# Four graph convolutions on one core: edge counts moved behind the first product, half of head 2 as a plain product, the last convolution's sum in two parts

## The chip, the cores and the metric

The kernel runs on one core of a Trainium2 chip. The metric is device microseconds of one execution, lower is better. Before the change the median of three runs is 456.34 us (456.27 to 457.62). The engines are named PE (TensorE matmul), PEld (TensorE weight load), DVE (VectorE), ACT (ScalarE), POOL (GpSimd) and SP (SyncE, which issues nearly all loads).

## What is computed

128 nodes with 768 features, 2048 edges with three relations. Four layers follow one another, each `x = layernorm(x + layer(x))`. Layer 0 is a graph attention network with 8 heads (the stretch called heads below), layer 1 a message network, layer 2 another attention network, layer 3 two relational convolutions. The first and the last matter here:

```python
def gat_conv(x, src, dst, W, a_src, a_dst, b, heads, out_ch):   # layer 0, heads = 8
    h = (x @ W).reshape(n, heads, out_ch)
    e = leaky_relu(alpha_src[src] + alpha_dst[dst], 0.2)
    p = exp(e - segment_max(e, dst)[dst])
    alpha = p / segment_sum(p, dst)[dst]
    return segment_sum(h[src] * alpha, dst) + b
def rgat_conv(x, W, q, k, b, src, dst, etype, ...):             # layer 3, twice
    xr = einsum('nd,rdf->rnf', x, W)                            # r = 0, 1, 2
    alpha = leaky_relu(xr[etype, dst] @ q + xr[etype, src] @ k, 0.2)
    e = exp(alpha - segment_max(alpha, dst)[dst])
    a = e / (segment_sum(e, dst)[dst] + 1e-16)
    return segment_sum(a * xr[etype, src], dst) + b
```

## The kernel before, in words

Edges are turned into dense 128 x 128 tables: `count_edges` (PE) multiplies one-hot rows that DVE makes (lines L1429, L1430) into the number of edges between each pair of nodes and relation, `cnt3`; DVE's `edge_counts` (L1376 to L1381) copies it out and derives `far3`, `cnt` and `far` (1e30 where there is no edge). Attention is then: scores for all pairs, a row minimum of the negated scores, an exponential, a multiplication by the counts.

All weights come through eight buffers `raw`, in the fixed order of SP's program: a chunk is 1152 KB, and its load is issued when PE has finished with the chunk eight places ahead of it (semaphore `used`). For head i of layer 0, `L0W1[i, a]` (a = 0, 1) are the two halves over the input features of the head's first weight, `L0W2[i, a]` those of its second, which comes two heads later.

A product `x @ chunk` is done in one of two ways. A plain one (`dense`, L432 and L440) multiplies in fp32; each matmul shows as two records in the trace. A split one (`split_half`, L453 to L455) needs both operands in two fp32r parts: ACT copies the high part of each half chunk (`hi`, L971), DVE subtracts it for the low part (`lo`, L1267), and PE does three short passes. The list `SPLIT` names the half chunks that are split, in order. Heads 0 and 1 are plain, heads 2 to 7 split.

Every engine works through its own list in written order. PE's for head g reads: `w1(g, 0)`, `turn(g-1)` (transposes the weights of the head before, L529, after DVE's `weights(g-1)`, L1303 to L1308), `w1(g, 1)`, `aggregate_T(g-1)` (L536), `w2(g-2, 0)`, `spread(g)` (L519, after DVE's `dots(g)`, L1291), `w2(g-2, 1)`. DVE's reads: `lo` of `L0W1[g+1, 0]`, `dots(g)`, `lo` of `L0W1[g+1, 1]`, `elu_in(g-1)` (L1319), `scores(g)`, `elu_end(g-1)`, `weights(g)`. `keep_busy` (L468) are matmuls without use that fill PE's waits.

At the end, the last convolution makes `xr` for relations 0 and 1 with split products and for relation 2 with a plain one in bank HP (L440); ACT copies each into `G` (L1240, L1247); DVE forms its two scalar products per node (L1650, L1656), PE spreads them over 128 columns for all three relations (`spread3`, L880), DVE makes the scores (L1403 to L1406), ACT the exponentials (L1180), DVE the weights and their sum (L1412), PE transposes them (`turn3`, L889), ACT copies them out (L1186), and PE sums the three relations (L952). DVE divides, adds to X (`residual`, L1371), takes the statistics (L1337, L1342) and normalizes.

Of the kernel before, what the change touches and what calls it, by code (L numbers as in the profile page):

```python
# [11 lines left out]
ALU = mybir.AluOpType  # L12
ACT = mybir.ActivationFunctionType

P = 128
# [8 lines left out]
REL = 3  # L24
# [18 lines left out]
def build(nc, io, out):  # L43
    ctx = ExitStack()
    with ctx:
        def sb(name, shape, dt=F32):
            return ctx.enter_context(nc.sbuf_tensor(name, shape, dt))
# [52 lines left out]
                    L3W[layer, r, a] = add(wr[:, 3 * a:3 * a + 3, :])  # L100
        N = len(chunks)

        SPLIT = [(L0W1[i, a], h) for i in range(FIRST, H0) for a in range(2) for h in range(2)]
        for layer in (1, 2):
            SPLIT += [(L3W[layer, r, a], h) for r in range(REL - 1) for a in range(2) for h in range(2)]
        r = REL - 1
# [34 lines left out]
        alph = sb("alph", [P, 2, 4])  # L141
        red = sb("red", [P, 2])
        low3 = sb("low3", [P, 2])
        inv3 = sb("inv3", [P, H3 + 1])
        qk = sb("qk", [P, KT, 8])
        qkn = sb("qkn", [P, 10, REL])
# [87 lines left out]
        def weight3_T(v):  # L234
            return by_parity(Hs[:, 0, :], v)
# [180 lines left out]
        def _(pe):  # L416
# [73 lines left out]
            def xt_ready(k, h):  # L490
                pe.wait_ge(ev(f"xt{h}"), k + 1)
# [3 lines left out]
            def w1(g, a, n, k, mid=None):  # L495
                if a == 0 and g not in (G0, G2) and not (g == G2 + 1):

                    pe.wait_ge(ev("h_out"), inner(g) if g < G0F else inner(g) - 1)
                if g in (G0, G2):
                    xt_ready(k, a)  # L500
                o = halves(HP) if width(g) == D else [(hbank(g), (0, C2))]
                if (n, 0) in SPLIT:
                    if g == FIRST and a == 0:
                        pe.wait_ge(ev("x_lo"), 1)
                    dense_split(HP, n)
                    return
                dense(o, left_x, n, range(3 * a, 3 * a + 3), a == 0, a == 1, mid)
# [101 lines left out]
            transposes(0, X)  # L609

            w1(0, 0, L0W1[0, 0], 0)
            count_edges()
            w1(0, 1, L0W1[0, 1], 0)
            pe.wait_ge(ev("ld_bst"), 16 * 4)
            pe.transpose(SB[:, 1, 0:NB], bst, ident[0:NB, 0:NB]).then_inc(ev("bst"), 1)
            keep_busy(6, SB[:, 0, :])
            spread(0)
            w1(1, 0, L0W1[1, 0], 0)  # L620
            turn(0)
# [315 lines left out]
            for r in range(REL - 1):  # L937
                for a in range(2):
                    product_chunk((HP, SB)[r], 2, r, a)
            pe.wait_ge(ev("xr_out"), REL + 2)  # L940
            for a in range(2):
                xt_ready(4, a)
                dense(halves(HP), left_x, L3W[2, 2, a], range(3 * a, 3 * a + 3), a == 0, a == 1, None, "xr_half" if a else None)
            keep_busy(12, AC[:, 1, :])
            spread3(H3)
            keep_busy(14, AC[:, 1, :])
            turn3(H3)
            keep_busy(4, AC[:, 1, :])
            pe.wait_ge(ev("turned3_out"), H3 + 1)
            for h in range(2):  # L950
                for r in range(REL):
                    last = pe.matmul(HP[:, h, 0:HALF], weight3_T(H3)[:, r * P:(r + 1) * P],  # L952
                                     half(G[:, r, :], h), start=r == 0, stop=r == REL - 1)
                last.then_inc(ev("summed_h"), 1)

        @block.scalar
        def _(act):
# [290 lines left out]
            exp3(H3)  # L1248
            turned3_out(H3)

        @block.vector
        def _(dve):
# [121 lines left out]
            def edge_counts():  # L1374
                dve.wait_ge(ev("counted"), 1)
                done(dve.tensor_copy(cnt3[:, :, :].rearrange("p r n -> p (r n)"), AC[:, 0, 0:REL * P]), "cnt_out")  # L1376
                step(dve.tensor_scalar(far3[:, :, :], cnt3[:, :, :], 0.5, BIG, ALU.is_lt, ALU.mult))
# [68 lines left out]
            elu_end(0)  # L1446
# [199 lines left out]
            for r in range(REL):  # L1646
                if r < REL - 1:
                    dve.wait_ge(ev("xr_out"), REL + r + 2)
                    for j in range(2):
                        step(dve.tensor_tensor_reduce(Hs[:, 1, :], G[:, r, :], G[:, 4 + j, :], 1.0, 0.0, ALU.mult, ALU.add,  # L1650
                                                      qkn[:, 8 + j, r:r + 1]))
                    continue
                for h in range(2):
                    dve.wait_ge(ev("xr_out"), REL + r + 2 + h)
                    for j in range(2):
                        step(dve.tensor_tensor_reduce(half(Hs[:, 1, :], h), half(G[:, r, :], h), half(G[:, 4 + j, :], h), 1.0, 0.0,  # L1656
                                                      ALU.mult, ALU.add, alph[:, 0, 2 * h + j:2 * h + j + 1]))
                done(dve.tensor_tensor(qkn[:, 8:10, r], alph[:, 0, 0:2], alph[:, 0, 2:4], ALU.add), "qk_out")
            scores3(H3)
            weights3(H3)  # L1660
            inverses(H3, H3 + 1)
            residual(2, inv3[:, H3:H3 + 1])
            norm_x(4, last=True)

        @block.gpsimd
# [48 lines left out]
```

## Time and profile before

| | before |
|---|---|
| median of three runs | 456.34 us |
| profiled execution, its own time | 452.8 us |
| its span, first to last instruction | 450.9 us |
| PE busy | 424.2 us (94%) |
| PE weight load busy | 344.0 us (76%) |
| DVE busy | 236.7 us (53%) |
| ACT busy | 138.3 us (31%) |
| loaded from memory | 109.74 MB |

The profiled execution is 3.5 us shorter than the median of the timed runs; 1.9 us of it lie around the span. A busy share is an average over the whole span: where PE is at 94% there are still places where it waits, and what such a place is worth is read from the instructions around it.

### The profile page before, as it was taken

How to read it: one execution, taken by the hardware profiler on the slowest of the kernel's cores; microseconds unless marked ns; L12 is line 12 of the kernel's file. 1: busy time of each engine (PE TensorE's matmuls, PEld its weight loads, DVE VectorE, ACT ScalarE, POOL GpSimd, SP SyncE). 2: the span in 40 equal slices, each digit the busy share in tenths (PEclk: the TensorE clock that was granted, in tenths of full speed). 3: DMA queues.
4: the chain of work that ended last, by engine and by line, in shares of the span. 5: the costliest groups of instructions: out<-in, count | busy, mean ns of one | idle time of the engine just before them, and what ended most of it. 6: DMA issues, size and time to landing. Idle time of an engine off the chain costs nothing.

```text
span 450.9 us, 6104 instructions
## 1 busy us (share of the span) xinstructions
PE 424.2 (94%) x2394; PEld 344.0 (76%) x2394; DVE 236.7 (53%) x524; ACT 138.3 (31%) x199; POOL 7.6 (2%) x19
## 2 busy tenths in 40 slices
PE   6797999999999999999999999998989999969994
PEld 3476778877866799998599979984456679968882
DVE  5569695778433587120154420053684556188743
ACT  2043444425112310000168821000224137256310
POOL 3000000000000000000000000000000000000000
PEclk9999999999999999999999999999999999999999
DMA  8999999999977409999990004583869919300000
GB/s 298 379 400 389 399 402 401 401 402 398 379 271 249 173 3 363 382 400 368 324 309 1 1 2 140 198 329 126 325 232 389 399 50 336 148 1 1 0 1 35
DMA packets 41619, 110.52 MB, mean 245 GB/s; under 512 B 4356, under 2 KB 4977, under 8 KB 41336
## 3 DMA queue, kind: packets, MB, share of 16 engines
q1 hardware_dynamic: 41160, 110.12, 66.0%
q8 instruction: 19, 0.31, 0.3%
q10 hardware_dynamic: 432, 0.02, 0.1%
q14 instruction: 8, 0.07, 0.0%
HBM read 109.74 MB, written 0.39 MB: 244 GB/s over the span
## 4 chain that ended last, share of the span: by engine, by line
PE 66%; issue 20%; DVE 9%; ACT 2%; DMA 1%; POOL 0%; ACTq 0%; POOLq 0%; DVEq 0%
PE AC L440 17%; PE AC L685 11%; PE HP L440 7%; PE TP L536 3%; PE AC L743 2%; PE HP L454 2%; PE HP L453 2%; PE HP L455 2%; PE HP L773 2%; PE SB L789 2%; PE TP L773 2%; PE AC L803 2%; PE SB L440 2%; PE TP L734 2%; PE SB L734 1%
## 5 line engine op out<-in xcount | busy, mean ns | idle before, releaser
L440 PE MATMUL AC<-raw,elT 128*128 128x384 f32 x256 | 85.6, 486 | 0.0
L1267 DVE TENSOR_TENSOR parts<-raw,parts 128x1152 fp32r<-128x1152 f32 x44 | 57.9, 1355 | 22.7 <-ACT parts L971 22.3
L440 PEld LDWEIGHTS AC<-raw,elT 128*128 128x128 f32 x256 | 47.2, 190 | 29.3 <-issue 0.4
L971 ACT ACTIVATE parts<-raw 128x1152 fp32r<-128x1152 f32 x44 | 49.3, 1158 | 8.1 <-PE HP L455 5.5
L685 PE MATMUL AC<-lay,raw 128*128 128x128 f32 x432 | 48.9, 275 | 0.0
L685 PEld LDWEIGHTS AC<-lay,raw 128*128 128x128 f32 x432 | 48.5, 192 | 0.2 <-issue 0.2
L453 PE MATMUL HP<-parts 128*128 128x384 f32 x108 | 38.6, 358 | 1.2 <-DVE parts L1272 0.6
L440 PE MATMUL HP<-raw,xT 128*128 128x384 f32 (+1 forms) x96 | 37.6, 540 | 0.1
L455 PE MATMUL HP<-parts 128*128 128x384 f32 x108 | 36.2, 335 | 0.0
L454 PE MATMUL HP<-parts 128*128 128x384 f32 x108 | 36.2, 335 | 0.0
L1291 DVE CUSTOM_DVE_ANT_0 tmp<-Hs,G 128x768 f32<-128x768 f32 (+1 forms) x24 | 20.9, 869 | 16.7 <-ACT Hs L1003 16.3
L440 PEld LDWEIGHTS HP<-raw,xT 128*128 128x128 f32 x96 | 17.6, 190 | 14.9 <-issue 9.1
L1545 DVE TENSOR_TENSOR parts<-tmp,parts 128x768 fp32r<-128x768 f32 x16 | 15.3, 958 | 18.0 <-ACT parts L1124 16.9
L453 PEld LDWEIGHTS HP<-parts 128*128 128x128 f32 x108 | 20.4, 189 | 2.7 <-DVE parts L1272 0.8
L1018 ACT ACTIVATE tmp<-tmp 128x768 f32<-128x768 f32 (+1 forms) x12 | 9.3, 772 | 42.4 <-DVE tmp L1325 42.4
L454 PEld LDWEIGHTS HP<-parts 128*128 128x128 f32 x108 | 20.3, 188 | 0.7
L455 PEld LDWEIGHTS HP<-parts 128*128 128x128 f32 x108 | 20.3, 188 | 0.0
L468 PEld LDWEIGHTS SB<-ident,ones 128*128 128x128 f32 x160 | 19.2, 192 | 1.2 <-issue 0.2
L468 PE MATMUL SB<-ident,ones 128*128 128x128 f32 x160 | 19.8, 276 | 0.0
L1319 DVE TENSOR_TENSOR tmp<-TP,biasT 128x384 f32<-128x384 f32 (+1 forms) x24 | 12.3, 512 | 12.5 <-PE TP L536 11.9
L1003 ACT ACTIVATE Hs<-HP 128x768 f32<-128x768 f32 (+1 forms) x12 | 8.8, 736 | 29.9 <-PE HP L432 13.4
L536 PEld LDWEIGHTS TP<-att,Hs 128*128 128x128 f32 x128 | 15.8, 192 | 1.1
(218 smaller groups left out, 579.8 us busy)
## 6 DMA issues: line engine op xcount, KB each, us to landing
raw<-L_gnn_W_dram SPq DMA_DIRECT2D x42, 1152.0 KB, 12.3
raw<-L_gnn_W_type_dram SPq DMA_DIRECT2D x12, 1152.0 KB, 6.6
raw<-L_gnn_W_dram SPq DMA_DIRECT2D x16, 768.0 KB, 5.4
raw<-L_gnn_msg_W_dram SPq DMA_DIRECT2D x6, 1152.0 KB, 14.0
raw<-L_gnn_agg_W_dram SPq DMA_DIRECT2D x4, 1152.0 KB, 7.4
G<-L_gnn_a_src_dram SPq DMA_DIRECT2D x10, 384.0 KB, 11.1
G<-L_gnn_a_dst_dram SPq DMA_DIRECT2D x10, 384.0 KB, 12.6
raw<-L_gnn_W_dram SPq DMA_DIRECT2D x6, 384.0 KB, 6.0
```

What stands on the lines that cost most here:

```text
L440: last = pe.matmul(o, left(kt), w[:, j, a:b], start=start and j == 0, stop=stop and j == k - 1)
L453: pe.matmul(o, xh, hi_of(k)[:, j, :], start=start and j == 0, stop=False)
L454: pe.matmul(o, xh, lo_of(k)[:, j, :], start=False, stop=False)
L455: last = pe.matmul(o, xl, hi_of(k)[:, j, :], start=False, stop=stop and j == 2)
L468: pe.matmul(bank[:, 0:P], ones[:, :], ident[:, :], start=True, stop=True)
L536: last = pe.matmul(block_of(TP, k), hbuf(g)[:, k * P:(k + 1) * P], wtT, start=True, stop=True)
L685: last = pe.matmul(block_of(AC, c), w_of(n)[:, j, c * P:(c + 1) * P], xm[t % 2][:, kt * P:(kt + 1) * P], start=False, stop=final and j == ...
L773: last = pe.matmul(block_of(pair, c), w_of(n)[:, kt % 3, c * P:(c + 1) * P], right[:, kt * P:(kt + 1) * P], start=kt == 0, stop=kt == KT - 1)
L971: act.activation(hi_of(k), half_of(k), ACT.Copy).then_inc(ev("hi_made"), 1)
L1267: dve.tensor_tensor(lo_of(k), half_of(k), hi_of(k).bitcast(F32), ALU.subtract).then_inc(ev("lo_made"), 1)
L1291: ins = dve.tensor_tensor_reduce(junk[:, 0:c], hbuf(g), arow(g)[j], 1.0, 0.0, ALU.mult, ALU.add, dot_of(g, j))
L1545: dve.tensor_tensor(el[:, 2 * (t % 2) + 1, :], tmp[:, t % 2, :], el[:, 2 * (t % 2), :].bitcast(F32), ALU.subtract)\
```

## The change

Three edits. First, PE does both halves of head 0's first product before `count_edges`, DVE does `dots(0)` before `edge_counts`, `far3` is made after `weights(0)`, and a `keep_busy(6)` goes. Second, `L0W1[2, 1]` leaves `SPLIT`, and with it the two `hi` and two `lo` of that chunk; PE multiplies it plainly. Third, in the last convolution relations 0 and 1 are scored, weighted and summed ahead of relation 2, against their own row minimum `low`; the minimum over all three, `lowest`, comes with relation 2, and the early sum is scaled by exp(lowest - low) when both are joined. Most of the `keep_busy` there goes.

```diff
-        SPLIT = [(L0W1[i, a], h) for i in range(FIRST, H0) for a in range(2) for h in range(2)]
+        SPLIT = [(L0W1[FIRST, 0], h) for h in range(2)]
+        SPLIT += [(L0W1[i, a], h) for i in range(FIRST + 1, H0) for a in range(2) for h in range(2)]
...
             w1(0, 0, L0W1[0, 0], 0)
+            w1(0, 1, L0W1[0, 1], 0)
             count_edges()
-            w1(0, 1, L0W1[0, 1], 0)
             pe.wait_ge(ev("ld_bst"), 16 * 4)
             pe.transpose(SB[:, 1, 0:NB], bst, ident[0:NB, 0:NB]).then_inc(ev("bst"), 1)
-            keep_busy(6, SB[:, 0, :])
             spread(0)
...
+            def sum2(r0, r1, pair, h, n):
+                pe.wait_ge(ev("turned2_out"), n)
+                for r in range(r0, r1):
+                    last = pe.matmul(pair[:, h, 0:HALF], weight3_T(H3)[:, r * P:(r + 1) * P], half(G[:, r, :], h),
+                                     start=r == r0, stop=r == r1 - 1)
+                last.then_inc(ev("early_sum" if r0 == 0 else "summed_h"), 1)
...
-            for a in range(2):
-                xt_ready(4, a)
-                dense(halves(HP), left_x, L3W[2, 2, a], range(3 * a, 3 * a + 3), a == 0, a == 1, None, "xr_half" if a else None)
-            keep_busy(12, AC[:, 1, :])
-            spread3(H3)
-            keep_busy(14, AC[:, 1, :])
-            turn3(H3)
-            keep_busy(4, AC[:, 1, :])
-            pe.wait_ge(ev("turned3_out"), H3 + 1)
...
+            dense(halves(HP), left_x, L3W[2, 2, 0], range(0, 3), True, False)
+            spread2(0, 2, AC[:, 0, :], 2)
+            xt_ready(4, 1)
+            dense(halves(HP), left_x, L3W[2, 2, 1], range(3, 6), False, True, None, "xr_half")
+            turn2(0, 2, AC[:, 1, :], 1)
+            keep_busy(2, SB[:, 1, :])
+            sum2(0, 2, TP, 0, 1)
+            spread2(2, 3, SB[:, 0, :], 3)
+            sum2(0, 2, TP, 1, 1)
+            keep_busy(5, SB[:, 1, :])
+            turn2(2, 3, SB[:, 1, :], 2)
+            keep_busy(2, AC[:, 1, :])
+            pe.wait_ge(ev("xr_out"), REL + 5)
+            for h in range(2):
+                sum2(2, 3, HP, h, 2)
...
             h_out(1, L0W1[1, 1])
-            hi_chunk(L0W1[2, 1])
             elu_exp(0)
...
+                act.wait_ge(ev("lowest2"), 1)
+                act.activation(weight3(H3)[:, 0:2 * P], score3(H3)[:, 0:2 * P], ACT.Exp, bias=run3[:, 0:1], scale=-1.0)\
+                   .then_inc(ev("exped2"), 1)
...
+            act.wait_ge(ev("lowest2"), 2)
+            act.activation(weight3(H3)[:, 2 * P:RN], score3(H3)[:, 2 * P:RN], ACT.Exp, bias=run3[:, 3:4], scale=-1.0)\
+               .then_inc(ev("exped2"), 1)
+            act.activation(run3[:, 5:6], run3[:, 0:1], ACT.Exp, bias=run3[:, 3:4], scale=-1.0).then_inc(ev("rescale"), 1)
...
+            dots(0)
             edge_counts()
-            dots(0)
             scores(0)
             weights(0)
+
+            step(dve.tensor_scalar(far3[:, :, :], cnt3[:, :, :], 0.5, BIG, ALU.is_lt, ALU.mult))
             lo_chunk(L0W1[2, 0])
             dots(1)
-            lo_chunk(L0W1[2, 1])
             elu_in(0)
...
+            dve.wait_ge(ev("rescale"), 1)
+            step(dve.scalar_tensor_tensor(total, total, scale, late_total, ALU.mult, ALU.add))
+            step(dve.tensor_scalar(total, total, TINY, None, ALU.add))
+            step(dve.reciprocal(inv, total))
+            step(dve.tensor_tensor(early_scale, scale, inv, ALU.mult))
+            for h in range(2):
+                dve.wait_ge(ev("early_sum"), h + 1)
+                step(dve.scalar_tensor_tensor(half(X[:, :], h), TP[:, h, 0:HALF], early_scale, half(X[:, :], h), ALU.mult, ALU.add))
+            residual(2, inv)
```

PE at the start of the program, before the change: L432 is head 0's product, L577 `count_edges`, L617 a transpose of biases, L519 `spread(0)`.

```order
L483 MATMUL TP<-ident,X 128x128 x6
L432 MATMUL HP<-raw,xT 128x384 x6
L577 MATMUL AC<-bias 128x384 x16
L432 MATMUL HP<-raw,xT 128x384 x6
L617 MATMUL SB<-ident,Hs 128x76
L468 MATMUL SB<-ident,ones 128x128 x6
L519 MATMUL SB<-ident,alph 128x128
```

The same place after the change (its lines stand two further on):

```order
L485 MATMUL TP<-ident,X 128x128 x6
L434 MATMUL HP<-raw,xT 128x384 x12
L579 MATMUL AC<-bias 128x384 x16
L618 MATMUL SB<-ident,Hs 128x76
L521 MATMUL SB<-ident,alph 128x128
```

The second half of the product now stands ahead of the counts, and nothing but the bias transpose stands between the counts and `spread(0)`.

PE at the end of the program, before the change: L440 is relation 2's product, L880 `spread3`, L889 `turn3`, L952 the sum.

```order
L440 MATMUL HP<-raw,xT 128x384 x12
L468 MATMUL AC<-ident,ones 128x128 x12
L880 MATMUL SB<-ident,qkn 128x128 x3
L468 MATMUL AC<-ident,ones 128x128 x14
L889 MATMUL SB<-ident,tmp 128x128 x3
L468 MATMUL AC<-ident,ones 128x128 x4
L952 MATMUL HP<-G,Hs 128x384 x6
```

The same place after the change: L944 is `spread2`, L951 `turn2`, L957 `sum2`.

```order
L442 MATMUL HP<-raw,xT 128x384 x6
L944 MATMUL AC<-ident,qkn 128x128 x2
L442 MATMUL HP<-raw,xT 128x384 x6
L951 MATMUL AC<-ident,tmp 128x128 x2
L470 MATMUL SB<-ident,ones 128x128 x2
L957 MATMUL TP<-G,Hs 128x384 x2
L944 MATMUL SB<-ident,qkn 128x128
L957 MATMUL TP<-G,Hs 128x384 x2
L470 MATMUL SB<-ident,ones 128x128 x5
L951 MATMUL SB<-ident,tmp 128x128
L470 MATMUL AC<-ident,ones 128x128 x2
L957 MATMUL HP<-G,Hs 128x384 x2
```

Four of the six matmuls of the sum, into bank TP, now stand ahead of the transpose of relation 2's weights, and two, into HP, behind it.

DVE at the end after the change, from relation 2's last scalar product on (L1711 to L1700 relation 2's scores and weights, L1717 to L1720 the joined factors, L1723 the early sum into X, L1403 the late sum):

```order
L1711 TENSOR_TENSOR qkn<-alph 128x2
L1692 SCALAR_TENSOR_TENSOR Hs<-SB,qkn 128x128
L1694 SCALAR_TENSOR_TENSOR Hs<-Hs 128x128
L1695 ISA Hs,run<-Hs,far 128x128
L1695 ISA run 128x1
L1713 TENSOR_TENSOR run<-run 128x1
L1700 ISA tmp,run<-tmp,cnt 128x128
L1700 ISA run 128x1
L1717 SCALAR_TENSOR_TENSOR run<-run 128x1
L1718 TENSOR_SCALAR run<-run 128x1
L1719 RECIPROCAL run<-run 128x1
L1720 TENSOR_TENSOR run<-run 128x1
```

Before the change the scores and weights of this place were of 384 columns, and two operations on one column (L1417, L1418) stood where four stand now; two additions to X (L1723) come after these rows.

## Rows read from the trace of the kernel before

**Rows 1.** The page, part 1: an engine's busy time, share, instructions.
```profile
PE 424.2 (94%) x2394; PEld 344.0 (76%) x2394; DVE 236.7 (53%) x524; ACT 138.3 (31%) x199; POOL 7.6 (2%) x19
```

**Rows 2.** PE in order of time, heads: start, duration (us), line, count, [idle before <-releaser].
```profile
13.92 2.77 PE L577 MATMUL AC<-bias 128*128 128x384 bf16 x16 [2.19 <-DVE bias L1430]
16.53 4.03 PE L432 MATMUL HP<-raw,xT 128*128 128x384 f32 x12
...
22.61 0.49 PE L519 MATMUL SB<-ident,alph 128*128 128x128 f32 x2 [0.60 <-DVE alph L1291]
...
41.17 0.33 PE L529 MATMUL SB<-ident,att 128*128 128x128 f32 x1 [2.38 <-DVE att L1308]
...
54.28 0.33 PE L529 MATMUL SB<-ident,att 128*128 128x128 f32 x1 [0.34 <-DVE att L1308]
...
85.66 0.27 PE L529 MATMUL SB<-ident,att 128*128 128x128 f32 x1
```

**Rows 3.** Stretches: busy us of PE, PEld, DVE, ACT, POOL; PE clock, DMA share, GB/s.
```profile
5.00:60.00 55.00, 49.49 (x225) 35.95 (x224) 40.43 (x99) 19.03 (x26) 0.00 (x0) 1.00 1.03 391
...
70.00:120.00 50.00, 50.00 (x244) 40.35 (x243) 34.33 (x61) 20.05 (x25) 0.00 (x0) 1.00 1.03 397
```

**Rows 4.** The load of chunk L0W1[3, 0] on SP: issue, and time to landing.
```profile
L317 SPq DMA_DIRECT2D raw<-L_gnn_W_dram x1: 4349/4349/4349, 20.3 to 20.3; - x1
...
DMA to landing us min/median/max: 19.7/19.7/19.7
```

**Rows 5.** ACT in order of time: the high parts of L0W1[3, 0] and L0W1[5, 0].
```profile
41.71 2.21 ACT L971 ACTIVATE parts<-raw 128x1152 fp32r<-128x1152 f32 x2
...
71.67 2.23 ACT L971 ACTIVATE parts<-raw 128x1152 fp32r<-128x1152 f32 x2 [1.08 <-DMA raw<-L_gnn_W_dram]
```

**Rows 6.** DVE in order of time, heads 2 and 4.
```profile
43.16 2.63 DVE L1267 TENSOR_TENSOR parts<-raw,parts 128x1152 fp32r<-128x1152 f32 x2
46.76 1.15 DVE L1319 TENSOR_TENSOR tmp<-TP,biasT 128x384 f32<-128x384 f32 x2 [0.97 <-PE TP L536]
...
72.94 2.63 DVE L1267 TENSOR_TENSOR parts<-raw,parts 128x1152 fp32r<-128x1152 f32 x2 [4.57 <-ACT parts L971]
...
84.37 0.29 DVE L1308 TENSOR_SCALAR att<-att,red 128x128 f32<-128x128 f32 x1
```

**Rows 7.** PE in order of time, the last convolution.
```profile
425.28 7.90 PE L440 MATMUL HP<-raw,xT 128*128 128x384 f32 x24
433.02 2.84 PE L468 MATMUL AC<-ident,ones 128*128 128x128 f32 x24
...
439.80 0.55 PE L889 MATMUL SB<-ident,tmp 128*128 128x128 f32 x3
...
441.08 4.04 PE L952 MATMUL HP<-G,Hs 128*128 128x384 f32 x12
```

**Rows 8.** DVE in order of time, the last convolution.
```profile
435.05 0.16 DVE L1658 TENSOR_TENSOR qkn<-alph 128x2 f32<-128x2 f32 x1
...
443.30 0.62 DVE L1371 SCALAR_TENSOR_TENSOR X<-HP,inv,X 128x384 f32<-128x384 f32 x1 [3.17 <-PE HP L952]
443.95 0.56 DVE L1337 BATCH_NORM_STATS2 st<-X 128x6 f32<-128x384 f32 x1
...
446.40 0.21 DVE L1342 BATCH_NORM_AGGREGATE mv<-st 128x2 f32<-128x12 f32 x1
```

**Rows 9.** ACT in order of time: the last convolution's exponentials.
```profile
438.42 0.61 ACT L1180 ACTIVATE tmp<-Hs,low 128x384 f32<-128x384 f32 x1 [4.71 <-DVE low L1406]
```

**Rows 10.** Groups by line and shape: count | busy us, mean ns | idle before.
```profile
L980 ACT ACTIVATE att<-att,red 128x128 f32<-128x128 f32 x14 | 5.6, 401 | 22.2 <-DVE red L1299 22.2
L990 ACT ACTIVATE att<-SB 128x128 f32<-128x128 f32 x14 | 3.9, 277 | 26.4 <-PE SB L529 26.4
...
L1299 DVE CUSTOM_DVE_ANT_0 att<-att,far 128x128 f32<-128x128 f32 x14 | 4.1, 292 | 0.5
```

**Rows 11.** A stretch behind the last matmul, columns as in rows 3.
```profile
445.10:449.50 4.40, 0.02 (x1) 0.00 (x0) 2.50 (x6) 0.00 (x0) 0.55 (x1) 1.00 0.13 48
```

More of the change, by code:

```diff
@@ L143, in build @@
         low3 = sb("low3", [P, 2])
+        run3 = sb("run3", [P, 8])
         inv3 = sb("inv3", [P, H3 + 1])
@@ L939, in _, with spread2 @@
                     product_chunk((HP, SB)[r], 2, r, a)
-            pe.wait_ge(ev("xr_out"), REL + 2)
-            for a in range(2):
-                xt_ready(4, a)
-                dense(halves(HP), left_x, L3W[2, 2, a], range(3 * a, 3 * a + 3), a == 0, a == 1, None, "xr_half" if a else None)
-            keep_busy(12, AC[:, 1, :])
-            spread3(H3)
-            keep_busy(14, AC[:, 1, :])
-            turn3(H3)
-            keep_busy(4, AC[:, 1, :])
-            pe.wait_ge(ev("turned3_out"), H3 + 1)
+            def spread2(r0, r1, bank, n):
+                pe.wait_ge(ev("qk_out"), n)
+                for r in range(r0, r1):
+                    last = pe.matmul(bank[:, (r - r0) * P:(r - r0 + 1) * P], qkn[:, 9, r:r + 1].broadcast_to((P, P)), ident[:, :],
+                                     start=True, stop=True)
+                last.then_inc(ev("spread2"), 1)
@@ new lines, in turn2 @@
+            def turn2(r0, r1, bank, n):
+                pe.wait_ge(ev("weights2"), n)
+                for r in range(r0, r1):
+                    last = pe.transpose(bank[:, (r - r0) * P:(r - r0 + 1) * P], weight3(H3)[:, r * P:(r + 1) * P], ident[:, :])
+                last.then_inc(ev("turned2"), 1)
+            def sum2(r0, r1, pair, h, n):
+                pe.wait_ge(ev("turned2_out"), n)
+                for r in range(r0, r1):
+                    last = pe.matmul(pair[:, h, 0:HALF], weight3_T(H3)[:, r * P:(r + 1) * P], half(G[:, r, :], h),
+                                     start=r == r0, stop=r == r1 - 1)
+                last.then_inc(ev("early_sum" if r0 == 0 else "summed_h"), 1)
@@ new lines, in _ @@
+            pe.wait_ge(ev("xr_out"), REL + 2)
+            xt_ready(4, 0)
+            dense(halves(HP), left_x, L3W[2, 2, 0], range(0, 3), True, False)
[7 more added lines that the diff above has]
+            sum2(0, 2, TP, 1, 1)
@@ L950, in _ @@
+            keep_busy(5, SB[:, 1, :])
+            turn2(2, 3, SB[:, 1, :], 2)
+            keep_busy(2, AC[:, 1, :])
+            pe.wait_ge(ev("xr_out"), REL + 5)
             for h in range(2):
[L951 to L954, printed above, removed]
+                sum2(2, 3, HP, h, 2)
@@ L1247, in _ @@
                     act.activation(half(G[:, r, :], h), (HP, SB)[r % 2][:, h, 0:HALF], ACT.Copy).then_inc(ev("xr_out"), 1)
-            exp3(H3)
-            turned3_out(H3)
+            act.wait_ge(ev("turned2"), 1)
+            act.activation(weight3_T(H3)[:, 0:2 * P], AC[:, 1, 0:2 * P], ACT.Copy).then_inc(ev("turned2_out"), 1)
+            act.wait_ge(ev("lowest2"), 2)
+            act.activation(weight3(H3)[:, 2 * P:RN], score3(H3)[:, 2 * P:RN], ACT.Exp, bias=run3[:, 3:4], scale=-1.0)\
+               .then_inc(ev("exped2"), 1)
+            act.activation(run3[:, 5:6], run3[:, 0:1], ACT.Exp, bias=run3[:, 3:4], scale=-1.0).then_inc(ev("rescale"), 1)
+            act.wait_ge(ev("turned2"), 2)
+            act.activation(weight3_T(H3)[:, 2 * P:RN], SB[:, 1, 0:P], ACT.Copy).then_inc(ev("turned2_out"), 1)
         @block.vector
@@ L1376, in edge_counts @@
                 done(dve.tensor_copy(cnt3[:, :, :].rearrange("p r n -> p (r n)"), AC[:, 0, 0:REL * P]), "cnt_out")
-                step(dve.tensor_scalar(far3[:, :, :], cnt3[:, :, :], 0.5, BIG, ALU.is_lt, ALU.mult))
                 step(dve.tensor_tensor(cnt[:, :], ident[:, :], cnt3[:, 0, :], ALU.add))
@@ L1645, in _ @@
             dve.wait_ge(ev("ld_qk2"), 32)
[L1646 to L1662, printed above, removed]
+            junk3 = tmp[:, 0, :]
+            for r in range(REL - 1):
+                dve.wait_ge(ev("xr_out"), REL + r + 2)
+                for j in range(2):
+                    ins = dve.tensor_tensor_reduce(junk3, G[:, r, :], G[:, 4 + j, :], 1.0, 0.0, ALU.mult, ALU.add, qkn[:, 8 + j, r:r + 1])
+                    if r and j:
+                        done(ins, "qk_out")
+                    else:
+                        step(ins)
@@ new lines, in _, with scores2 @@
+            low, total, late, lowest, late_total, scale, inv, early_scale = (run3[:, i:i + 1] for i in range(8))
+            def scores2(n, r0, r1, bank, low):
+                dve.wait_ge(ev("spread2"), n)
+                s = score3(H3)[:, r0 * P:r1 * P]
+                step(dve.scalar_tensor_tensor(s.rearrange("p (r n) -> p r n", n=P), bank[:, 0:(r1 - r0) * P].rearrange("p (r n) -> p r n", n=P),
+                                              -1.0, qkn[:, 8, r0:r1].unsqueeze(2).broadcast_to((P, r1 - r0, P)), ALU.mult, ALU.subtract))
+                step(dve.scalar_tensor_tensor(s, s, SLOPE, s, ALU.mult, ALU.min))
+                return dve.tensor_tensor_reduce(s, s, far3[:, r0:r1, :].rearrange("p r n -> p (r n)"), 1.0, 3e38, ALU.add, ALU.min, low)
@@ new lines, in weights2 @@
+            def weights2(n, r0, r1, total):
+                dve.wait_ge(ev("exped2"), n)
+                w = weight3(H3)[:, r0 * P:r1 * P]
+                done(dve.tensor_tensor_reduce(w, w, cnt3[:, r0:r1, :].rearrange("p r n -> p (r n)"), 1.0, 0.0, ALU.mult, ALU.add, total),
+                     "weights2")
+            done(scores2(1, 0, 2, AC[:, 0, :], low), "lowest2")
+            weights2(1, 0, 2, total)
+            r = REL - 1
+            for h in range(2):
+                dve.wait_ge(ev("xr_out"), REL + r + 2 + h)
+                for j in range(2):
+                    step(dve.tensor_tensor_reduce(half(junk3, h), half(G[:, r, :], h), half(G[:, 4 + j, :], h), 1.0, 0.0,
+                                                  ALU.mult, ALU.add, alph[:, 0, 2 * h + j:2 * h + j + 1]))
@@ new lines, in _ @@
+            done(dve.tensor_tensor(qkn[:, 8:10, r], alph[:, 0, 0:2], alph[:, 0, 2:4], ALU.add), "qk_out")
+            step(scores2(2, 2, 3, SB[:, 0, :], late))
+            done(dve.tensor_tensor(lowest, low, late, ALU.min), "lowest2")
+            weights2(2, 2, 3, late_total)
+            dve.wait_ge(ev("rescale"), 1)
+            step(dve.scalar_tensor_tensor(total, total, scale, late_total, ALU.mult, ALU.add))
+            step(dve.tensor_scalar(total, total, TINY, None, ALU.add))
+            step(dve.reciprocal(inv, total))
```

## The prediction

> **What bounds the kernel now.** The page comes first: PE is busy 94% of the span [rows 1], so time can only be won where PE waits or does work without use. Then PE in order of time. In the heads the reader is to see four places: 2.19 us of idling ahead of the edge counts (DVE is still making one-hots), the second half of head 0's product behind them, 0.60 us ahead of spread(0), and 2.38 us ahead of turn(1), which waits for DVE's weights [rows 2]. Third the loads, by stretches: from 5 to 60 us and from 70 to 120 us the DMA engines are at a share of 1.03 and move 391 and 397 GB/s [rows 3], and one chunk takes 19.7 us from issue to landing [rows 4]: the queue is always full, and the loads, not PE, set when a chunk is there. Last the end: the last product ends at 425.28 + 7.90 = 433.18 us, the sum of the three relations starts at 441.08 and takes 4.04 us [rows 7], and between them PE only fills time while DVE and ACT make the weights. So two stretches wait on DVE, and the first has a second limit behind it, the loads.
>
> **The heads.** PE's half product is 12 records; a record follows the one before after (4.04 - 0.49)/11 = 0.323 us (an estimate that takes the last record as 0.49 us), 3.88 us in all. After the change it starts where the first half leaves off, some 2.2 us before 13.92, at 11.6, and ends at 15.6; the counts run from 15.4 to 18.2 (2.77 us [rows 2]), long after the one-hots, so that the 2.19 us go. ACT's copy and DVE's dots(0) follow the product, not the counts: spread(0), which began (22.61 - 16.53) = 6.1 us after that half product did, could begin at 17.7 but waits for the counts and the bias transpose until 18.1. That is 4.5 us earlier. edge_counts now stands between dots(0) and scores(0) on DVE, an estimate of 1.8 us without far3; weights(0) then comes at about 22.9, and turn(0), which did not wait before, waits some 0.6 us. Lead: 3.9 us.
>
> The plain half of head 2 takes two high parts (2.23 us a pair [rows 5]) from ACT and two low parts (2.63 us a pair [rows 6]) from DVE, and these stood ahead of weights(1). Without them weights(1) comes about when PE reaches turn(1), near 35.4 instead of 41.17. PE pays for it: 12 long records instead of 18 short ones, more by at least 0 and at most the whole 3.88 us; I take 0.75. It lies inside the waits that follow. Lead at turn(1): 5.7 us.
>
> Now the loads. L0W1[3, 0] lands at 20.3 + 19.7 = 40.0 us [rows 4]; its high part was started at 41.71 [rows 5], so it can move by 1.75 us and no more. DVE's low part stood 0.18 us later than it needed (43.16, against 1.27 us after ACT's start), and DVE's wait of 0.97 us for PE [rows 6] goes. Together 2.9 us: turn(2) moves from 54.28 to about 51.4, and PE, whose work between the two is 54.28 - 0.34 - 41.17 = 12.8 us and which would be there at 48.2, waits 3.2 us instead of 0.34. Two heads on it is tighter: ACT already waits 1.08 us for L0W1[5, 0] and starts at 71.67; DVE idles 4.57 us for that, starts at 72.94, and then works without a pause to the end of weights(4) at 84.37 + 0.29 = 84.66 [rows 5, 6]. PE's turn(4) is at 85.66 [rows 2]; 0.06 us is the way from DVE to PE (41.17 came that long after its weights). So turn(4) can move by 85.66 - 84.72 = 0.94 us, whatever lead PE has, since the bytes ahead of that chunk, their order and the rate stay. The leads before it count only as far as they exceed this. Heads 5 to 7 are taken to have more room, and everything behind to be driven by PE, so that this lead stays. **Term one: -0.94 us.** Its bounds: 0 (the chunk lands as much later), and 2.9 (the lead at turn(2) survives because the chunk lands earlier). I take the value of the row that bounds it.
>
> The Trainium skill (DMA: Bandwidth & Descriptors, section Where 436 GB/s comes from) gives two ceilings, 435 GB/s of the fabric and about 358 of the memory side, and says that the second binds loads. The trace has 391 to 401, between the two, so the lower does not hold here; by the upper one some 8% would be left, an estimate from that page, and the chunk could land about 5 us earlier, which is the first rival.
>
> **The end.** All times are those of the old trace. Half a product from 425.28 ends its issue at 429.16. The early spread (4 records of 0.112 us, from 24 records in 2.84 us [rows 7]) takes 0.45 us, so relation 2's product, copy and scalar products come 0.45 us later: their last result at 435.05 + 0.16 + 0.45 = 435.66 [rows 8]. The early scores, exponential and weights lie beside the second half product. Of 256 columns the trace has none: between 0.29 us (128 columns [rows 10]) and 0.62 (the dearest on 384 [rows 8]) per DVE operation, between 0.40 [rows 10] and 0.61 [rows 9] for ACT's exponential; at either end ACT's early exponential is done by about 432.3, before DVE is needed for relation 2's second half at 434.3. So they cost nothing but 0.45.
>
> PE then has the early transpose, waits for ACT's copy (behind relation 2's copy) until about 434.65, sums half 0 of relations 0 and 1 (4 records, 1.29 us) until 435.95, and only then spreads relation 2: to DVE at 436.44. From here one chain: three operations on 128 columns with gaps and a read, 0.96 us; the minimum, 0.2; ACT's exponential 0.40 [rows 10] and 0.15 to DVE; weights 0.29 and the way of the sum, 0.33: 438.5. Four operations on one column at about 0.2 each (0.16 [rows 8] and a gap): 439.3. Two early sums into X, 0.62 and a gap each [rows 8]: 440.6. Then the late sums and statistics, twice 0.62 + 0.56 and gaps, 2.5: 443.1. Aggregation stood at 446.40 [rows 8]. PE does not bind any more: transpose at 438.6, ACT's copy 0.28 [rows 10], one matmul for half 0 done at 440.1, for half 1 at 440.8, each before DVE asks for it. The rescaling exponential on one column is not in the trace; between 0 and the 0.40 of 128 columns, it ends by 438.45, before DVE's 438.5. **Term two: 446.40 - 443.1 = -3.3 us.** Bounds: each of the some 14 dependent steps dearer by 0.05 gives -2.6; early sums that fit without holding the late spread give -3.7. Where its cover goes: DVE was idle 3.17 us for PE [rows 8]; now DVE is the chain, and each new DVE operation counts.
>
> **Sum.** -0.9 - 3.3 = -4.2 us, from the profiled execution's 452.8 to 448.6. The timed runs' median is 3.5 us above that execution; the difference is taken as it is: 456.34 - 4.2 = 452.1 us.
>
> **Rivals.** First, the loads follow PE: L0W1[5, 0] lands earlier, the lead of turn(2) is kept, 456.34 - 2.9 - 3.3 = 450.1. For it: nothing but that landings are as old as their issue, and issue is partly set by PE. Against it: a share of 1.03 all the way [rows 3]. 12%.
>
> Second, the end gives half: DVE is now in line for fourteen small steps, and if the late spread, the minimum and the joining cost 1.6 us more, or the late sum waits for PE, the end gives 1.7: 453.8. For it: the wait of 3.17 us that is removed is refilled by DVE's own work. Against: every step has a row near it. 15%.
>
> Third, slower: PE's clock. The wait of 3.2 us at turn(2) is longer than any in the heads before, and shorter ones follow at turn(3) and turn(4). If the clock falls to 1.2 GHz there and the waits keep it down, each 2 us of it cost 1 us: PE has 2.9 us of lead to lose, then the end's 3.3, then 1.4 to be measurably slower, 7.6 us in all, which is 15 us at the low level; at 16 us the time is 458.0. Against it: after the last matmul PE is idle 4.4 us with the granted clock still 1.00 [rows 11], and 2.38 us at turn(1) left 1.00 in that stretch [rows 2, 3]. 5%.
>
> The Trainium skill (TensorE: Matmul & The Clock Gate, section HAM oscillation) says that a PE which waits for transfers again and again starts every burst at half rate. The trace has not shown it: its waits left the clock at 1.00; with the rule the time would be the third rival's.
>
> **Numbers.** Forecast (3.0 to 5.3 us won) 66%, the rivals 12, 15 and 5%, an unnamed rest 2%. 0.3% is 1.4 us, about what can be told from no change. The second rival still wins 2.5 us at its middle; a third of it falls below 1.4. So faster 86%, same 9%, slower 5%. The forecast alone: 451.0 to 453.4. For 8 in 10 the range takes in most of the second rival and the edge of the first: 450.2 to 454.6.
>
> **What would show it.** In the changed profile: counts directly behind 24 records of product, and spread(0) near 18.1; no wait at turn(1), about 3 us at turn(2), about 0.6 at turn(4); ACT's high part of L0W1[5, 0] again near 71.7 with a wait for DMA; the last head's work about 0.9 us earlier; from the last split product to the aggregation 17.8 us instead of 21.1. Wrong it is if that chunk lands well before 71.6, if PE's clock leaves 1.00, or if DVE waits for PE between the weights and the last statistics.

## The result: 450.04 us, ratio 0.986, just below the predicted range

The changed kernel took 450.04 us (median of four runs, 449.05 to 450.74) against 456.30 for the kernel before in the same comparison; the ratio is 0.9861, interval 0.9827 to 0.9895. Forecast were 452.1 us and a range of 450.2 to 454.6: the direction was right, the time 0.16 us outside the range. The runs made after this comparison hold 87 executions of before, with a mean of 454.8 us and a median of 454.7, from 452.4 to 457.6; one more, of 459.5 us in a slower state, is left out. Of the changed kernel there are ten in all, mean 449.75. By these means the change is worth 5.0 us; the forecast sum was 4.2.

The profiled execution of the changed kernel takes 450.27 us, its span is 448.5. Its page answers to [rows 1] with the busy line, and with the line of the clock (40 slices, tenths of full speed), which before was 9 throughout:

```profile
PE 422.0 (94%) x2334; PEld 339.6 (76%) x2334; DVE 236.1 (53%) x533; ACT 136.9 (31%) x200; POOL 7.6 (2%) x19
...
PEclk9999899999999999999999989999999999999998
```

The heads, PE in order of time, answering to [rows 2]:

```profile
5.68 9.38 PE L434 MATMUL HP<-raw,xT 128*128 128x384 f32 x24
15.39 2.77 PE L579 MATMUL AC<-bias 128*128 128x384 bf16 x16 [0.33 <-DVE bias L1461]
...
18.55 0.43 PE L521 MATMUL SB<-ident,alph 128*128 128x128 f32 x2
...
36.57 0.33 PE L531 MATMUL SB<-ident,att 128*128 128x128 f32 x1 [0.27 <-DVE att L1340]
...
51.83 0.33 PE L531 MATMUL SB<-ident,att 128*128 128x128 f32 x1 [2.48 <-DVE att L1340]
...
85.45 0.33 PE L531 MATMUL SB<-ident,att 128*128 128x128 f32 x1 [0.50 <-DVE att L1340]
```

The counts stand behind the product, spread(0) comes at 18.55 instead of 22.61, and the wait ahead of turn(1) is 0.27 us instead of 2.38: turn(1) is 4.6 us earlier. Then the lead goes: turn(2) waits 2.48 us, turn(4) waits 0.50 and is only 0.21 us earlier than in the first trace of before. What took it stands in ACT's and DVE's rows, answering to [rows 5, 6]:

```profile
72.42 2.22 ACT L994 ACTIVATE parts<-raw 128x1152 fp32r<-128x1152 f32 x2 [2.70 <-DMA raw<-L_gnn_W_dram]
```
```profile
73.68 2.63 DVE L1299 TENSOR_TENSOR parts<-raw,parts 128x1152 fp32r<-128x1152 f32 x2 [4.81 <-ACT parts L994]
...
85.11 0.28 DVE L1340 TENSOR_SCALAR att<-att,red 128x128 f32<-128x128 f32 x1
```

ACT is ready earlier and waits 2.70 us for L0W1[5, 0] instead of 1.08; the chunk lands at 72.39, and turn(4) follows 13.06 us later, as long as the prediction's chain says (84.72 - 71.64 = 13.08). Stretches show the clock (columns as in [rows 3], the clock after POOL's busy time) at 0.50, the level of 1.2 GHz, twice; such a stretch is called a fall of the clock below:

```profile
52.85:56.27 3.42, 3.42 (x13) 3.42 (x12) 0.32 (x1) 0.67 (x1) 0.00 (x0) 0.50 1.04 384
...
264.48:267.89 3.41, 3.38 (x15) 3.01 (x16) 0.56 (x1) 0.49 (x1) 0.00 (x0) 0.50 0.00 0
```

The first follows the wait at turn(2) and takes 1.58 us of PE's lead, which the load takes anyway. The second is in the message layer, which the change does not touch; it costs 1.25 us, and is the reason why this trace is only 2.4 us shorter than the first trace of before. (A third fall begins at 445.39 us, behind the last matmul, where PE has nothing more to do.)

The end, PE and then DVE, answering to [rows 7, 8]:

```profile
437.17 1.46 PE L957 MATMUL TP<-G,Hs 128*128 128x384 f32 x4
438.46 1.28 PE L470 MATMUL SB<-ident,ones 128*128 128x128 f32 x10
439.58 0.27 PE L951 MATMUL SB<-ident,tmp 128*128 128x128 f32 x1
439.69 0.61 PE L470 MATMUL AC<-ident,ones 128*128 128x128 f32 x4
440.31 1.53 PE L957 MATMUL HP<-G,Hs 128*128 128x384 f32 x4
```
```profile
436.57 0.16 DVE L1711 TENSOR_TENSOR qkn<-alph 128x2 f32<-128x2 f32 x1
437.44 0.29 DVE L1692 SCALAR_TENSOR_TENSOR Hs<-SB,qkn 128x128 f32<-128x128 f32 x1 [0.71 <-PE SB L944]
...
440.34 1.27 DVE L1723 SCALAR_TENSOR_TENSOR X<-TP,run,X 128x384 f32<-128x384 f32 x2
441.64 0.62 DVE L1403 SCALAR_TENSOR_TENSOR X<-HP,run,X 128x384 f32<-128x384 f32 x1
...
444.00 0.21 DVE L1374 BATCH_NORM_AGGREGATE mv<-st 128x2 f32<-128x12 f32 x1
```

From the start of relation 2's product (426.35) to the aggregation (444.00) it is 17.65 us; before it was 446.40 - 425.28 = 21.12: 3.47 us less, where 3.3 were forecast. DVE's wait of 3.17 us for the sum is gone; it runs from the weights to the statistics without one.

### The profile page after: what moved, and what is told of

It is laid out like the page before. It is cut to its first block, busy times and chain, and to the rows that moved or that the text cites. A ratio compares the mean times of both kernels' runs of the same rounds, so it can differ in the third digit from the quotient of the medians.

```text
span 448.5 us, 5994 instructions
## 1 busy us (share of the span) xinstructions
PE 422.0 (94%) x2334; PEld 339.6 (76%) x2334; DVE 236.1 (53%) x533; ACT 136.9 (31%) x200; POOL 7.6 (2%) x19
## 4 chain that ended last, share of the span: by engine, by line
PE 58%; issue 19%; DVE 8%; DMA 7%; SPq 4%; ACT 2%; POOL 0%; POOLq 0%; DVEq 0%
PE AC L442 15%; PE AC L685 11%; DMA raw<-L_gnn_W_dram 7%; PE HP L442 5%; PE AC L743 2%; PE TP L538 2%; PE SB L789 2%; PE HP L773 2%; PE TP L773 2%; PE AC L803 2%; PE SB L442 2%; PE TP L734 2%; DVE parts L1299 2%; PE HP L457 1%; PE HP L456 1%
## 5 line engine op out<-in xcount | busy, mean ns | idle before, releaser
L1299 DVE TENSOR_TENSOR parts<-raw,parts 128x1152 fp32r<-128x1152 f32 x42 | 55.2, 1355 | 29.4 <-ACT parts L994 29.1
L994 ACT ACTIVATE parts<-raw 128x1152 fp32r<-128x1152 f32 x42 | 47.1, 1158 | 18.8 <-DMA raw<-L_gnn_W_dram 13.3
L442 PE MATMUL HP<-raw,xT 128*128 128x384 f32 (+1 forms) x108 | 41.8, 534 | 0.1
L455 PE MATMUL HP<-parts 128*128 128x384 f32 x102 | 37.2, 365 | 1.9 <-DVE parts L1299 0.7
L457 PE MATMUL HP<-parts 128*128 128x384 f32 x102 | 34.9, 342 | 0.0
L456 PE MATMUL HP<-parts 128*128 128x384 f32 x102 | 34.7, 340 | 0.0
L442 PEld LDWEIGHTS HP<-raw,xT 128*128 128x128 f32 x108 | 19.7, 190 | 15.8 <-issue 8.9
L455 PEld LDWEIGHTS HP<-parts 128*128 128x128 f32 x102 | 19.9, 195 | 3.6 <-DVE parts L1304 0.8
L456 PEld LDWEIGHTS HP<-parts 128*128 128x128 f32 x102 | 19.7, 193 | 0.7
L457 PEld LDWEIGHTS HP<-parts 128*128 128x128 f32 x102 | 19.6, 192 | 0.0
L538 PE MATMUL TP<-att,Hs 128*128 128x128 f32 x128 | 16.2, 275 | 0.0
## 6 DMA issues: line engine op xcount, KB each, us to landing
G<-L_gnn_a_dst_dram SPq DMA_DIRECT2D x10, 384.0 KB, 12.9
```

What stands on the lines that cost most here:

```text
L455: pe.matmul(o, xh, hi_of(k)[:, j, :], start=start and j == 0, stop=False)
L456: pe.matmul(o, xh, lo_of(k)[:, j, :], start=False, stop=False)
L457: last = pe.matmul(o, xl, hi_of(k)[:, j, :], start=False, stop=stop and j == 2)
L538: last = pe.matmul(block_of(TP, k), hbuf(g)[:, k * P:(k + 1) * P], wtT, start=True, stop=True)
L994: act.activation(hi_of(k), half_of(k), ACT.Copy).then_inc(ev("hi_made"), 1)
L1299: dve.tensor_tensor(lo_of(k), half_of(k), hi_of(k).bitcast(F32), ALU.subtract).then_inc(ev("lo_made"), 1)
```

## The experiments

Each of the larger comparisons ran beside its own executions of the kernel before; means are of all executions of a kernel.

**The two kernels again.** No edit.

> The kernel before, unchanged, for a second trace and more times. Theory A (the first profiled execution of before, 452.8 us, was an unusually quick one, and the usual ones lose time where the granted clock falls to 1.2 GHz): times of 455 to 457.5 us, a trace whose span is 2 to 5 us longer than 450.9 and shows two or more stretches at 0.5 that the first trace did not have, at PE's waits of 1 to 2.4 us. Theory B (timed executions load more slowly than the profiled one): the span is longer too, but the clock stays at 1.00 and the chunks of heads 3 to 5 land 2 us or more later. Theory C (chance between executions): this trace is again near 451 us.

> The changed kernel, unchanged, for a second trace and more times. Theory A: 449 to 451 us, ratio 0.983 to 0.990, with one or two stretches at clock 0.5, none of them longer than 4 us. Theory B: the same time, no stretch at 0.5 needed. Theory C: with more times the ratio moves to 0.991 or 0.992, the 3.5 to 4.2 us of the instruction times.

Measured: before 455.08 us (12 runs, mean 454.9), no different from before's other executions (1.0008, 0.9988 to 1.0029). Its span is 452.3, and it shows one stretch at 0.5 ahead of the last matmul:

```profile
264.81:268.22 3.41, 3.38 (x15) 3.01 (x16) 0.56 (x1) 0.49 (x1) 0.00 (x0) 0.50 0.00 0
```

The changed kernel: 449.89 (6 runs), ratio 0.989 (0.9861 to 0.992). So the changed kernel's time held, and it was before's that moved: 456.34 was the median of three executions above the middle, and 452.8 is one near the lower end. Theory A asked for two or more falls and a span 2 us longer, and got one fall and 1.4 us; theory B is out, for the chunks land 1.0 us later and not 2; theory C's ratio of 0.991 lies inside the changed kernel's interval, 0.992 at its edge. In the 82 executions of before that the comparisons list with their mean clock, time and clock go together (correlation -0.87): seven with 0.999 take 452.9 us in the mean, nineteen with 0.989 take 455.9.

**The edits apart.** Edits 1 and 2 (heads) and edit 3 (end), each alone in the kernel before.

> Edits 1 and 2 alone (counts behind the product, half of head 2 plain); the last convolution as before. By the loads that bind at head 4 it gives 0 to 0.9 us in instruction times: 455.4 to 456.3 us, ratio 0.998 to 1.000. Theory A adds what the clock no longer loses at the two waits above 2 us that are gone: 453 to 455, ratio 0.993 to 0.997. If the loads did not bind (the first rival of the prediction), 453.4 and the lead of 2.9 us seen at turn(4) and later in its trace.

> Edit 3 alone (relations 0 and 1 of the last convolution early); the heads as before. Its own sum is 3.3 us, the trace of the changed kernel shows 3.5: 452.8 us, ratio 0.992 to 0.993, under every theory. If it gives 5 us or more, the end holds what the prediction missed, for instance a fall of the clock in the long waits filled by matmuls without use.

Measured: the heads 452.87 us, ratio 0.9962 (0.9939 to 0.9985), mean 453.2, so 1.6 us; the end 450.66, ratio 0.9912 (0.9882 to 0.9942), mean 450.6, so 4.2 us; the trace of the end alone shows the same 3.47 us from the start of relation 2's product to the aggregation. The end is the larger part, as forecast. The two add up to 5.8 us, and both together gave 5.0; each interval is wider than that difference. The heads' time lies where theory A and the first rival put it, but turn(4) in their trace is at 85.71 us, 13.06 behind the landing of L0W1[5, 0], and has no lead of 2.9. So the heads give more in timed runs than the traces tell (below).

**What holds the heads.** Ten matmuls without use ahead of turn(2); small loads issued later, with DVE's first use of one of them moved from head 4 to head 6; both. The first piece of code is the first run, the second the second run in part.

```diff
+                if g == 3:
+                    pe.wait_ge(ev("turned_out"), 2)
+                    keep_busy(10, SB[:, 1, :])
                 turn(g - 1)
```
```diff
-                    if n == L0W1[g - 3, 1] + RAW + 2:
+                    if n == {3: 12, 4: 17, 5: 20, 6: 22, 7: 26, 8: 29}[g]:
...
-                if n == L0W1[5, 0]:
+                if n == L0W1[7, 1]:
...
-                if n == 10:
+                if n == 26:
```

> The changed kernel with 10 matmuls without use before turn(2), where all traces with edits 1 and 2 show the clock at 0.5 for 3.4 us. The stretch at 0.5 goes; turn(3) comes earlier by up to 0.7 us, then waits for DVE. By the loads that bind at head 4, turn(4) stays at the landing of L0W1[5, 0] plus 13.1 us and the time stays at 449.9 (449.4 to 450.3). If the fall is what eats the lead, turn(4) comes 1.5 us earlier and the time is 448.4.

> The changed kernel with small loads issued later (edge data and node types, the bias L0_gnn_b2, attention rows of heads 3 to 8), all still before their use: some 2.7 MB fewer ahead of L0W1[5, 0]. If the loads bind at head 4, that chunk lands 4 to 6 us earlier (66 to 68), PE keeps at turn(4) the 0.9 us of lead that it has at turn(3) after the fall of the clock, and the time drops by 0.5 to 0.8 us to 449.1 to 449.4. If the loads don't bind, nothing moves: 449.9.

> Both of the two before: the loads out of the way and no fall of the clock at turn(2). If both together are what took the lead, the lead of 2.4 to 2.9 us at turn(2) reaches the end of the heads: 2.2 us below the changed kernel, 447.7 (447.2 to 448.2), ratio to before 0.984 to 0.985. If something else holds the heads, it stays above 449.

Measured: filled 449.63 us (mean 449.5), the fall is gone and nothing that can be told from chance is won; late loads 448.10 (mean 447.75, ratio 0.9855, 0.9821 to 0.9890); both 447.16 (mean 447.2, ratio 0.9836, 0.9807 to 0.9865). turn(4) of the three, in this order:

```profile
85.68 0.33 PE L531 MATMUL SB<-ident,att 128*128 128x128 f32 x1 [0.38 <-DVE att L1343]
```
```profile
82.06 0.27 PE L531 MATMUL SB<-ident,att 128*128 128x128 f32 x1
```
```profile
83.06 0.27 PE L531 MATMUL SB<-ident,att 128*128 128x128 f32 x1
```

With late loads L0W1[5, 0] lands at 64.8 and 65.8 us instead of 72.4, ACT no longer waits for it, as its row in the second kernel shows:

```profile
66.88 2.21 ACT L994 ACTIVATE parts<-raw 128x1152 fp32r<-128x1152 f32 x2
```

Then turn(4) waits for nothing either, and comes 3.4 and 2.4 us earlier than in the changed kernel's first trace. Such a lead reaches the end: in all 18 traces of the study the way from turn(4) to the matmuls of L755 in the message layer takes 175.7 to 175.9 us, and from there to relation 2's product 163.8 us plus what falls of the clock cost. This shows that the load held the heads. What was moved behind that chunk is 2.4 MB by the traces' list of loads (four attention rows and a bias of 384 KB each, 440 KB of edge data and node types), not the 2.7 of the expectation. The second kernel won more than expected, and its trace has no fall at turn(2) although nothing was filled; that the one comes from the other is not shown, since its timed runs spread from 445.8 to 449.9 us. The kernel with both has the lowest mean, but the 0.6 us between the two are within their spread.

**The clock in the heads of before.** Matmuls without use in its two waits (9 ahead of the counts, 10 ahead of turn(1)), and four more traces of before.

> The kernel before with matmuls without use in the two waits of the heads (9 before the counts, 10 before turn(1)), so that PE doesn't stand still there; nothing else moves. If the usual execution of before loses time because the clock falls at these two waits, the time drops by 1 to 1.7 us against before (453.0 to 453.8, the value of edits 1 and 2 alone) and the spread of its times narrows. If what edits 1 and 2 win comes from the order of the work alone, the time stays within 0.4 us of before, 454.3 to 455.2.

> The kernel before once more, for the places where the clock falls in an execution. If the falls that edits 1 and 2 take away are at the two waits of the heads, at least one in two of these four traces shows a stretch at 0.5 that begins between 12 and 18 or between 39 and 46 us, and turn(2) then comes 1.2 to 1.7 us later than 54.3. If the falls of before are only at other places (264, 305, 331 or 398 us), none does, and what edits 1 and 2 win beyond the landing of L0W1[5, 0] is not from the clock there.

> As before_t1: a second look. The landing of L0W1[5, 0] between 71.6 and 73.8 us; turn(4) no earlier than 13.06 us after it; if turn(4) is later than that by over 1 us, PE's own lateness and not the load set it.

> As before_t1: a third look, with the same two readings (where the clock is at 0.5, and turn(4) against the landing of L0W1[5, 0]).

> As before_t1: a fourth look, with the same two readings (where the clock is at 0.5, and turn(4) against the landing of L0W1[5, 0]).

Measured: filled 453.60 us (mean 454.0, two runs above 456), ratio 0.9983 (0.9958 to 1.0008): 0.8 us by the means, not clear of nothing, and the spread did not narrow. Of the four traces (455.58, 452.90, 454.15, 455.67 us) one shows the fall in the heads, right after the wait at turn(1), and not one in two:

```profile
40.94 0.35 PE L529 MATMUL SB<-ident,att 128*128 128x128 f32 x1 [2.39 <-DVE att L1308]
41.11 4.12 PE L440 MATMUL AC<-raw,elT 128*128 128x384 f32 x7
```
```profile
41.12:44.53 3.41, 3.41 (x7) 1.88 (x7) 3.34 (x6) 2.38 (x3) 0.00 (x0) 0.50 1.04 388
```

There the way from turn(1) to turn(2) takes 14.8 us instead of 13.1: 1.7 us. In the others the clock falls at 401.6 and 402.7 us, where PE waits in the first relational convolution, or at 266.5. So the theory that falls in the heads are usual in before failed; they are occasional.

The same traces show another spread. With before's heads (these four, the two earlier ones and the kernel with edit 3 alone) turn(0) is at 26.4 to 28.2 us, each time 12.9 to 13.0 us after DVE's last one-hot, and turn(4) at 85.2 to 87.1, mean 86.16. That is 0.2 to 1.6 us behind the landing plus 13.06, in three of the four new traces over 1 us: there PE's own lateness, and not the load, sets turn(4). With both head edits (the changed kernel twice, the filled one, and the heads alone) turn(4) is at 85.04 to 85.71, mean 85.47, each time the landing plus 13.05 to 13.06. The means differ by 0.7 us.

**The start made later, and each head edit alone.** Three more copies of an index table on DVE ahead of the one-hots (1.15 us), in both kernels; then edit 1 and edit 2 alone.

```diff
+            for _ in range(3):
+                step(dve.tensor_copy(iota16[:, :], iota[:, :]))
             for t in range(ET):
                 dve.tensor_scalar(ohd[:, t, :], iota16[:, 0:P], idf[:, 0, t:t + 1], None, ALU.is_equal)
```

> The kernel before with three more copies of the index table on DVE ahead of the one-hots (some 1.6 us, the values unchanged), so that the counts come later. If before passes lateness on, turn(0) moves from about 27 to 28.7 us, turn(4) to 87.3 to 87.6, 1 us or more behind the landing of L0W1[5, 0] plus 13.06, and the time grows by 1.3 to 1.7 us to 456.1 to 456.5. If something holds before as well, the time stays within 0.5 us of before.

> The changed kernel with the same three copies ahead of the one-hots. If the load holds the heads, turn(0) moves by up to 1.6 us, but turn(4) stays at the landing of L0W1[5, 0] plus 13.06 us, and the time stays at 449.4 to 450.2. If the lead reaches the end as in the first rival, the time grows by 1.3 to 1.7 us to 451.2.

> Edit 1 alone (counts behind the product). Its lead of about 4 us at turn(0) is partly lost at turn(1), which still waits for DVE behind the two low parts; it needs no more than 0.9 us at turn(4), so by the load it gives the same as both edits: turn(4) at the landing plus 13.06 us, 452.8 to 454.2. If the two edits add up, it gives about half, 453.7 to 454.

> Edit 2 alone (half of head 2 plain). It removes the 2.38 us of waiting at turn(1) and pays 0.75 us on PE: a lead of 1.2 to 1.7 us at turn(1), less where the counts come late. turn(4) at the landing plus 13.06 us or up to 0.5 us later, 453.0 to 454.5, and no fall of the clock near 41 us.

Measured: before with the delay 456.12 us, ratio 1.0045 (1.0011 to 1.0079); the changed kernel with it 451.03, ratio 0.9931 (0.9906 to 0.9955). Their turn(4):

```profile
88.61 0.27 PE L529 MATMUL SB<-ident,att 128*128 128x128 f32 x1
```
```profile
85.35 0.33 PE L531 MATMUL SB<-ident,att 128*128 128x128 f32 x1 [0.39 <-DVE att L1340]
```

Before passes the lateness on: 2.4 us behind its landing (73.12) plus 13.06. Part of it is a fall of the clock at 15.99 us, behind a wait of 3.77 us for the one-hots. The changed kernel swallows it: 72.29 plus 13.06. But its time did not stay where it was expected: by the means it grew by 1.5 us (451.30 against 449.75), as much as the first rival would give. Turn(4) speaks against the rival, and so does the clock. Its trace is at 0.5 from 263.5 to 270.3 and again from 403.5, which costs it 2.8 us behind turn(4). Its ten timed runs have a mean clock of 0.985, the changed kernel's ten 0.993; and at a like clock (0.987 to 0.993 here, 0.989 to 0.990 there) they take 449.6 to 450.3 us, the changed kernel 450.1 to 450.7. So the growth goes with the clock. Why the clock fell more often in these runs stays open.

Edit 1 alone: 453.42 us, ratio 0.9982 (0.9955 to 1.0009); turn(4) at 86.36, the landing (73.30) plus 13.06. Its trace shows the fall at turn(1), at 40.2 us, although its wait there is not longer than before's; that of edit 2 alone shows none there. Edit 2 alone: 453.61, ratio 0.9989 (0.9964 to 1.0014); turn(4) at 84.93, 0.29 us behind that sum. Both times lie within what was expected; in the traces either edit alone reaches the load or nearly, and neither time is clear of no change. By the means they give 0.9 and 0.5 us, together about the 1.6 of both, so the times alone can't tell a lead that the load holds from edits that add up; the traces and the late loads do.

## Why the prediction was right and wrong, step by step

**The end, right.** 3.3 us were forecast, the traces show 3.47, the edit alone 4.2 in timed runs, with an interval of 2.6 to 5.4. Relation 2's scalar products came later by the early spread, DVE became the chain, each of its one-column operations took 0.15 to 0.22 us, PE's last two matmuls were ready in time. The second rival (the end gives half) is out.

**The heads, right in the mechanism, uncertain in size.** The load of L0W1[5, 0] cuts the lead: ACT waits longer for it, turn(4) follows its landing by 13.06 us whatever PE did before, and when the load comes earlier the lead stays. Term one was 0.94 us, the slack of one execution. Over seven traces with before's heads that slack is 0.2 to 1.6 us, so it was luck that the one at hand lay at their mean, 0.9; and the chunk lands 0.2 us later with both edits (72.4 against 72.2 in the mean), which leaves 0.7. Of this some 0.2 come from the fall of the clock at turn(1) in one of the seven. In timed runs the heads give 1.6, interval 0.7 to 2.8. The 0.9 us between the traces and the timed runs lie within that interval, at its edge, and stay open; the mean clock of the timed runs does not settle it, being 0.993 with the edits and 0.992 without. The first rival (the loads follow PE) is out, though its 450.1 is nearest to the measured time: with both edits and the loads in their old places the chunk landed at 72.0 to 72.7 us, not before 71.6, and the loads had to be moved for the lead to stay.

**The third rival's mechanism came, without its price.** The clock did fall at turn(2), in all four traces that have both head edits, the loads where they were and no matmuls without use ahead of it, for 3.4 us each time, so one of the prediction's own signs of being wrong came true. It costs nothing there that can be told: with the wait filled, turn(4) stayed at the landing plus 13.05 us, and the mean time at 449.5 against 449.75. The argument against the rival was that 4.4 us without a matmul at the end left the clock at 1.00 [rows 11]. That stretch stopped too early: in the same trace the clock falls at 450.03 us, 4.9 us behind the last matmul, and stays there to the end of the span.

```profile
450.03:450.88 0.85, 0.00 (x0) 0.00 (x0) 0.00 (x0) 0.00 (x0) 0.00 (x0) 0.50 0.00 0
```

In all 18 traces it falls 2.5 to 5.1 us behind the last matmul. The other argument, that the wait of 2.38 us at turn(1) left the clock at 1.00, holds for six of the seven traces with before's heads. The Trainium skill (TensorE: Matmul & The Clock Gate, section HAM oscillation) says that a PE which waits for transfers again and again starts its bursts at half rate; the traces agree at turn(2), where PE waits for DVE and the burst behind the wait ran at 0.50, and not at turn(1) in those six. In the trace with late loads a wait of 1.56 us at turn(2) left the clock at 1.00.

**The failed step: "The timed runs' median is 3.5 us above that execution; the difference is taken as it is".** This is the term of the sum that was mis-sized: 456.34 stood for a usual execution of before, and the runs put one at 454.7. Neither number was a middle. 452.8 us is near the lower end of before's executions (452.4 to 457.6); 456.34 was the median of three, 1.6 us above that of 87. (The 1.9 us around the span are no part of the 3.5, as the section on the profile has it: they are in 452.8 already, and the changed kernel's execution has 1.8.) The forecast sum set against 454.7 gives 450.5, inside the range; the measured time differs from it by 0.5. So of the 2.1 us by which the forecast was off, 1.6 are the baseline. The other 0.5 are the heads and the end together being worth more than 4.2 us, 5.0 by the means; which of the two has it, the intervals don't tell. The range took its width from costs of the edits and none from how far executions of one kernel lie apart.

## What to carry to other kernels

A lead that is won early counts only as far as the next thing that does not move with it: follow it through ACT's waits for loads before it is added to the sum, and then look at which small loads stand ahead of the one that binds. Here issuing 2.4 MB of small loads later was worth some 2 us more (449.75 - 447.75), against 1.6 of the head edits themselves. Where a few tenths of a per cent matter, three executions do not give a baseline: ask for the clock and span of several before the sum is set against one. And a row that is to show that something does not happen must reach to the end of what it looks at: the stretch behind the last matmul showed a clock of 1.00 because it stopped 0.5 us before the fall.

## What the runs showed of the hardware

The granted clock falls in the same places from one execution to another, but not in each. In seven of the 18 traces of this study it falls at 262 to 267 us, where PE runs matmuls of one row (L755) and then waits 0.58 us; in seven at 398 to 405 us, around waits of 1.5 and 1.2 us; in six at turn(2) or turn(1), behind a wait of 2.2 to 3.6 us; in one at the counts, behind a wait of 3.77 us. Each of these stretches but one (6.8 us) is 3.4 us long. A stretch takes 1.6 to 1.8 us in the heads, where it costs nothing if a load binds behind it; 1.2 to 1.4 us at 262 to 267; 0.6 us at 398 to 405. Behind the last matmul the clock falls in all 18. Executions of before differ by up to 5 us, and some 3 of it go with their mean clock (452.9 us at 0.999, 455.9 at 0.989).
